# A graph network on one core: the three stages over the nodes rebuilt in unrolled batches of four tiles

**Profile.** How to read it: one execution, slowest core, us unless ns; L and a number is a source line. 1 busy time by engine, 2 the same in 40 slices (tenths; PEclk the granted TensorE clock), 3 DMA queues, 4 the chain that set the end, 5 groups by cost and what they waited for, 6 DMA issues and landing times. The chain is left out here.

```text
span 2315.6 us, 52831 instructions
## 1 busy us (share of the span) xinstructions
PE 1755.0 (76%) x14630; PEld 1208.8 (52%) x14630; DVE 1750.4 (76%) x6288; ACT 1323.0 (57%) x1879; POOL 1417.7 (61%) x1421
## 2 busy tenths in 40 slices
PE   2568878875787887599967888787878787887842
PEld 1445555544554554455435666555656555655642
DVE  4368988975788888733358888888888888888867
ACT  0168888873787887524335455455554554545556
POOL 3057777771777777600167777777777777777600
PEclk9998999995999999869768888898898898889976
DMA  2201000001001000012144444444444444444401
GB/s 37 65 14 16 14 14 14 14 14 17 14 14 15 14 14 14 18 34 77 54 122 127 120 128 127 121 125 125 125 129 121 129 124 127 128 123 129 112 16 40
DMA packets 150063, 161.28 MB, mean 70 GB/s; under 512 B 75095, under 2 KB 124838, under 8 KB 149926
## 3 DMA queue, kind: packets, MB, share of 16 engines
q0 software_dynamic: 56576, 125.79, 21.6%
q1 hardware_dynamic: 93350, 34.17, 5.8%
HBM read 147.79 MB, written 12.06 MB: 69 GB/s over the span
## 5 line engine op out<-in xcount | busy, mean ns | idle before, releaser
L689 POOL DMA_INDIRECT rows<-tab_x,idx x784 | 774.9, 988 | 280.7 <-issue 231.5
L898 ACT CAST counts<-banks 128x700 bf16<-128x700 f32 x972 | 649.1, 791 | 127.5 <-PE banks L866 120.6
L866 PE MATMUL banks<-comp_hot,lo_hot 128*128 128x350 bf16 x1944 | 472.4, 332 | 128.7 <-DVE comp_hot L907 112.3
L689 POOL DMA_INDIRECT rows<-tab_p,idx x296 | 302.6, 1022 | 170.5 <-issue 89.0
L907 DVE TENSOR_SCALAR comp_hot<-wide,comp 128x700 bf16<-128x700 f16 x972 | 392.1, 403 | 0.0
L689 POOL DMA_INDIRECT rows<-tab_h,idx x296 | 301.8, 1020 | 140.0 <-issue 89.6
L1405 PE MATMUL banks<-WQ,eaT 32*128 32x289 f32 x1568 | 229.1, 490 | 199.2 <-DVE s L1495 197.9
L1495 DVE TENSOR_TENSOR s<-rows,banks 128x578 f32<-128x578 f32 x392 | 279.4, 753 | 112.4 <-DMA rows<-tab_x,idx 89.1
L1509 DVE SCALAR_TENSOR_TENSOR hid<-s,rstd,be1b 128x256 f32<-128x256 f32 x784 | 341.1, 477 | 0.0
L1461 ACT ACTIVATE hid<-hid 128x1024 f32<-128x1024 f32 x196 | 207.2, 1057 | 180.4 <-DVE hid L1509 180.4
L906 DVE TENSOR_SCALAR lo_hot<-iota,lo 128x128 bf16<-128x128 bf16 x972 | 262.7, 270 | 54.2 <-issue 50.9
(11 more groups left out here) (269 smaller groups left out, 1893.3 us busy)
## 6 DMA issues: line engine op xcount, KB each, us to landing
ebuf<-in_edge_attr SPq DMA_DIRECT2D x98, 128.0 KB
rows<-tab_x,idx POOLq DMA_INDIRECT x784
n_xc<-in_x SPq DMA_DIRECT2D x12, 448.0 KB, 3.8
rows<-tab_p,idx POOLq DMA_INDIRECT x296, 2.4
rows<-tab_h,idx POOLq DMA_INDIRECT x296, 2.4
tab_x<-n_tab SPq DMA_DIRECT2D x7, 578.0 KB, 3.6
tab_x<-n_tab SPq DMA_DIRECT2D x7, 433.5 KB, 3.6
idx<-in_src SPq DMA_DIRECT2D x172, 4.0 KB, 1.8
```

The source lines that it names most:

```text
L689: nc.gpsimd.indirect_dma_start(out=rows[u][:, j, :], out_offset=None, in_=table[:, :], in_offset=bass.IndirectOffsetOnAxis(ap=idx[u][:, j: ...
L866: last = nc.tensor.matmul(Z[slot][:, b * 512:b * 512 + HB], lo_hot[oh][:], comp_hot[oh][:, b * HB:(b + 1) * HB], start=True, stop=True)
L898: nc.scalar.copy(to.rearrange("p (b a) w -> p b a w", b=2), of.rearrange("p b (a w) -> p b a w", w=W)).then_inc(f_act, 1)
```

**Old kernel.**

- median of 3 runs: 2320.05 us (2307.6 to 2324.79)
- the profiled execution: time, span: 2317.34 us, 2315.6 us
- mean granted clock of TensorE: 0.87
- PE busy / PE weight loads: 1755.0 us (76%) / 1208.8 us (52%)
- DVE busy: 1750.4 us (76%)
- ACT busy: 1323.0 us (57%)
- POOL busy: 1417.7 us (61%)
- DMA: 161.28 MB, mean 70 GB/s

**Reference program.**

```python
x = layernorm(x + L0(x))          # two mean-aggregating graph convolutions, 128 -> 16 -> 128
x = layernorm(x + L1(x, edge))    # a message network over the edges, then a node update

# L0
mean = segment_sum(x[src], dst) / max(deg, 1)
h   = relu(mean @ W1 + b1 + x @ R1)               # 16 columns
L0  = (segment_sum(h[src], dst) / max(deg, 1)) @ W2 + b2 + h @ R2
# L1
m   = gelu(layernorm(concat(x[src], edge) @ W1 + b1) * g1 + be1)   # 256 columns
agg = segment_sum(m @ W2 + b2, dst)
u   = concat(x, agg) @ Wu + bu
L1  = gelu(layernorm(u) * gu + beu) + x
```

**Change tried.**

`hidden_stage`: TensorE reads `sums` directly for all 49 tiles, in three parts to three pairs of banks. VectorE works on 8, 20 and 21 tiles at once, writes the table without a copy, and writes h times the degree, and the degree. These are transposed and placed in rows 64 to 80 of the second half of `sums`, under the 49 rows that the second pass fills.

`x1_stage`: one product of 81 rows per tile gives the aggregation, h @ R2 and b2, all times the degree, and VectorE multiplies by the inverse degree and adds x, which was loaded during the preparation. x1 is normalised by GpSimd, which takes the power -0.5 itself, and its transpose is kept for all tiles. The table needs one product of 288 columns per tile in place of two of 416 and 256; the scaling by g1, which was in the weights, is a multiplication by VectorE after it, and the squares are taken before it.

`update_stage`: TensorE also computes x1 @ Wu, the bias and the degree's part, which `x1_stage` computed and kept before, and reads `sums` directly. GpSimd takes the power and the shifts of both layer norms and adds beu; ScalarE applies the first norm from PSUM.

All three are unrolled, in 13 batches of up to 4 tiles with three buffers in the last two stages. The buffers of L0 alone are freed before `x1_stage`. The bias is split in bf16 parts by GpSimd during the first node stage, which else is unchanged. In this cut, removed lines are left out, since the functions above show them.

```diff
+SWR2 = sb("SWR2", [KZ, C])
+b2Wu = sb("b2Wu", [1, C])
+WAX = sb("WAX", [C, QW])
+Wua = sb("Wua", [C, C])
+g1x = sb("g1x", [P, QW])
+bias = sb("bias", [PARTS, QW + C], bf16)
+ones3 = sb("ones3", [PARTS, P], bf16)
+rowA = sb("rowA", [P, QW + C])
...
+            for k in range(PARTS):
+                sp.dma_start(SWR2[k * H0:(k + 1) * H0, :], A["L0_W2"]).then_inc(s_wc, 16)
+            sp.dma_start(SWR2[HZ:HZ + H0, :], A["L0_R2"]).then_inc(s_wc, 16)
+            sp.dma_start(SWR2[HZ + H0:KZ, :], A["L0_b2"][None, :]).then_inc(s_wc, 16)
...
+            sp.dma_start(x1s[:, 0:NT - 1, :],
+                         x[0:(NT - 1) * P, :].rearrange("(t p) c -> p t c", p=P)).then_inc(s_keepx, 16)
...
+BATCH = 4
+NBT = -(-NT // BATCH)
+tiles_in = lambda m: range(BATCH * m, min(BATCH * m + BATCH, NT))
+many = lambda tab, a, n: tab[a * P:(a + n) * P, :].rearrange("(t p) c -> p t c", p=P)
...
+                for a, n, z in PART:
+                    for k in range(n):
+                        last = nc.tensor.matmul(zbanks[z][:, k * 32:k * 32 + H0 + 1],
+                                                sums[0:TC, 0, (a + k) * P:(a + k + 1) * P], S[:], start=True,
+                                                stop=True)
+                    last.then_inc(s_m, 1)
...
+                    pe.wait_ge(s_hd, done[m])
+                    b, k = divmod(m, 4)
+                    if b == 3:
+                        pe.wait_ge(s_read, 1)
+                    w = 32 * len(tiles_in(m))
+                    last = nc.tensor.transpose(
+                        banks[TURN[b]][0:w, k * P:(k + 1) * P],
+                        hdz[:, m * BATCH:m * BATCH + w // 32, :].rearrange("p t c -> p (t c)"), ident[:])
+                    if k == 3 or m == NBT - 1:
+                        last.then_inc(s_T, 1)
...
+                    act.wait_ge(s_T, b + 1)
+                    n = min(16, NT - 16 * b)
+                    to = sums[HZ:KZ, 1, 16 * b * P:(16 * b + n) * P].rearrange("p (t c) -> p t c", c=P)
+                    for q in range(min(n, BATCH)):
+                        of = banks[TURN[b]][32 * q:32 * q + H0 + 1, 0:-(-n // BATCH) * P]
+                        nc.scalar.copy(to[:, q::BATCH, :], of.rearrange("p (t c) -> p t c", c=P))
...
+        PA, PT, PB = (0, 1), (2, 3), (4, 5, 6, 7)
...
+            def z_products(pe, m):
+                need(pe, s_u, m - 1)
+                for k, t in enumerate(tiles_in(m)):
+                    last = nc.tensor.matmul(banks[PA[m % 2]][:, k * C:(k + 1) * C], sums[0:KZ, 1, t * P:(t + 1) * P],
+                                            SWR2[:], start=True, stop=True)
+                last.then_inc(s_A, 1)
+            def turn(pe, m):
+                pe.wait_ge(s_x1, m + 1)
+                need(pe, s_Tsb, m - 1)
+                for k, t in enumerate(tiles_in(m)):
+                    last = nc.tensor.transpose(banks[PT[m % 2]][:, k * P:(k + 1) * P], x1s[:, t, :], ident[:])
+                last.then_inc(s_T, 1)
+            def table_products(pe, m):
+                pe.wait_ge(s_Tsb, m + 1)
+                for t in tiles_in(m):
+                    to = banks[PB[t % 4]][:, 0:QW]
+                    need(pe, s_sq, t - 3)
+                    need(pe, s_g, t - 3)
+                    nc.tensor.matmul(to, ones3[:], bias[:, 0:QW], start=True, stop=False)
+                    nc.tensor.matmul(to, x1T[:, t, :], WAX[:], start=False, stop=True).then_inc(s_B, 1)
+            @block.tensor
+            def _(pe):
+                z_products(pe, 0)
+                z_products(pe, 1)
+                for m in range(NBT):
+                    turn(pe, m)
+                    if m + 2 < NBT:
+                        z_products(pe, m + 2)
+                    if m > 0:
+                        table_products(pe, m - 1)
+                table_products(pe, NBT - 1)
+            def front(v, m):
+                u, n = m % D, len(tiles_in(m))
+                v.wait_ge(s_A, m + 1)
+                need(v, s_x1, m - D + 1)
+                for k, t in enumerate(tiles_in(m)):
+                    last = nc.vector.scalar_tensor_tensor(
+                        out=us[u][:, k, :], in0=banks[PA[m % 2]][:, k * C:(k + 1) * C], scalar=invdeg[:, t:t + 1],
+                        in1=x1s[:, t, :], op0=ALU.mult, op1=ALU.add)
+                last.then_inc(s_u, 1)
+                v.wait_ge(s_u, m + 1)
+                for k in range(n):
...
+            def scale_table(v, m):
+                need(v, s_st[m % D], 16 * (m // D))
+                for k, t in enumerate(tiles_in(m)):
+                    v.wait_ge(s_sq, t + 1)
+                    nc.vector.tensor_tensor(out=tabs[m % D][:, k, 1:RW], in0=banks[PB[t % 4]][:, 0:QW], in1=g1x[:],
+                                            op=ALU.mult).then_inc(s_g, 1)
+            @block.vector
+            def _(v):
+                for m in range(NBT + D):
+                    if m < NBT:
+                        front(v, m)
+                    if m >= D:
+                        scale_table(v, m - D)
+            @block.gpsimd
+            def _(pool):
+                nc.gpsimd.tensor_copy(rel[:], rel0[:])
+                nc.gpsimd.tensor_copy(base[:], base0[:])
+                pool.wait_ge(s_deg, 16)
+                for m in range(NBT):
+                    u, n = m % D, len(tiles_in(m))
+                    pool.wait_ge(s_var, m + 1)
+                    nc.gpsimd.tensor_scalar(rstds[u][:, 0:n], ags[u][:, 0:n, 1], EPS, None,
+                                            ALU.add).then_inc(s_rstd, 1)
+                    pool.wait_ge(s_rstd, 2 * m + 1)
+                    nc.gpsimd.tensor_tensor(out=rstds[u][:, 0:n], in0=rstds[u][:, 0:n], in1=halfs[:, 0:n],
+                                            op=ALU.pow).then_inc(s_rstd, 1)
+                    pool.wait_ge(s_rstd, 2 * m + 2)
+                    for k, t in enumerate(tiles_in(m)):
+                        last = nc.gpsimd.tensor_scalar(x1s[:, t, :], us[u][:, k, :], ags[u][:, k, 0:1],
+                                                       rstds[u][:, k:k + 1], ALU.subtract, ALU.mult)
+                    last.then_inc(s_x1, 1)
+                    first = BATCH * m * P
+                    nc.gpsimd.memset(sums[:, 1, first:SUMW if m == NBT - 1 else first + BATCH * P], 0.0)
+                def keep_turned(m):
+                    n = len(tiles_in(m))
+                    act.wait_ge(s_T, m + 1)
+                    nc.scalar.copy(x1T[:, BATCH * m:BATCH * m + n, :], tiles(PT[m % 2], n, P)).then_inc(s_Tsb, 1)
+                def squares(m):
+                    need(act, s_st[m % D], 16 * (m // D))
+                    for k, t in enumerate(tiles_in(m)):
+                        act.wait_ge(s_B, t + 1)
+                        nc.scalar.activation(junk[:, k, :], banks[PB[t % 4]][:, 0:H1], ACT.Square,
+                                             accum_out=tabs[m % D][:, k, 0:1]).then_inc(s_sq, 1)
+                for m in range(NBT):
+                    keep_turned(m)
+                    if m > 0:
+                        squares(m - 1)
+                squares(NBT - 1)
...
+                for m in range(NBT):
+                    need(pe, s_z, m - 3)
+                    for k, t in enumerate(tiles_in(m)):
+                        to, at = banks[m % 4][:, k * C:(k + 1) * C], slice(t * P, (t + 1) * P)
+                        nc.tensor.matmul(to, ones3[:], bias[:, QW:QW + C], start=True, stop=False)
+                        nc.tensor.matmul(to, degrow[:, at], b2Wu[:], start=False, stop=False)
+                        nc.tensor.matmul(to, x1T[:, t, :], Wua[:], start=False, stop=False)
                         for h in range(HH):
+                            last = nc.tensor.matmul(to, sums[:, h, at], W2Wu[:, h, :], start=False,
+                                                    stop=h == HH - 1)
+                    last.then_inc(s_A, 1)
...
+            def first_moments(v, m):
+                u, n = m % D, len(tiles_in(m))
+                v.wait_ge(s_A, m + 1)
+                for k in range(n):
+                    last = nc.vector.bn_stats(sts[u][:, k, :], banks[m % 4][:, k * C:(k + 1) * C])
...
+            def by_gamma(v, m):
+                u, n = m % D, len(tiles_in(m))
+                v.wait_ge(s_z, m + 1)
+                nc.vector.tensor_tensor(out=ws[u][:, 0:n, :], in0=ws[u][:, 0:n, :], op=ALU.mult,
+                                        in1=gub[:, :].unsqueeze(1).broadcast_to((P, n, C))).then_inc(s_mg, 1)
+            def second_moments(v, m):
+                u, n = m % D, len(tiles_in(m))
+                v.wait_ge(s_gelu, m + 1)
+                need(v, s_y, m - D + 1)
+                nc.vector.scalar_tensor_tensor(out=u2s[u][:, 0:n, :], in0=x1s[:, BATCH * m:BATCH * m + n, :],
+                                               scalar=2.0, in1=ws[u][:, 0:n, :], op0=ALU.mult,
+                                               op1=ALU.add).then_inc(s_u2, 1)
...
+            @block.vector
```

(197 more changed lines are left out.)

465 lines of the change are left out of this document (89 added, 376 removed).

**Outcome.** Faster: a run takes 2.5% less time than it did.

With the change the kernel takes 2255.65 us in the median (2253.05 to 2261.75), beside 2313.82 us (2306.4 to 2324.79) for the kernel before in the same comparison: the ratio is 0.9749 (95% interval 0.9698 to 0.9800). It is about 58 us faster, a little over half of the 108 us that were forecast, and the time lies outside the forecast range.

What follows compares the result with a forecast made beforehand. TensorE was taken to bound the x1 stage and, as busiest engine, the rebuilt update stage. 2320 - 78 (x1) - 30 (update) - 3 (hidden) gave about 2210 us; predicted 2212 us, between 2180 and 2250.

Steps and rivals of the forecast that it cites:

- falling by 30: Update stage: without table reloads and with three buffers the busiest engine sets it, making it 82 us, 30 less.
- eight f32 passes a tile: Update stage, TensorE: eight f32 passes instead of four, which took 35.2 us for 196, so about 70 us.
- the forecast 82: Update stage: about 70 us of TensorE passes plus 12 for fill and final store.
- the way to slower: GpSimd's short dependent power steps per batch: at 16 us (x1) and 15 (update), stages of 220 and 210 us, kernel 2440.
- 78 were forecast: x1 stage: less TensorE work per tile brings it near 118 us with some waits, 78 less.
- the forecast's 62 us at half clock: x1 stage: some 17 tiles in 62 us at low clock, the other 32 in 47 us, the end 6.
- the forecast of less than 1 us a tile: x1 stage: GpSimd's time per tile, estimated below 1 us.
- 3 were forecast: Hidden stage: still 98 passes at half clock, 22.02 us; the copies behind them leave a gain of some 3 us.
- the extra load of x: Preparation: it has waits enough to take the added load of x.

**Why the prediction was half right.**

**The main cause.** The change made the kernel only 58 us faster and not 108, because the rebuilt update stage went from 102.9 to 136.5 us instead of falling by 30; 18.5 us that the x1 stage gave beyond its forecast hid a part of that. The one-row f32 product of the update stage (the degree times a folded bias, once per tile) holds TensorE at 1.2 GHz: granted clock 0.50, 2.33 us a tile, 49 tiles, 114 us busy without a gap. With that product spread over 128 rows, 127 of them zero, the clock was 1.00 in the middle of the stage, a tile took 1.24 us, the stage 95.9 us and the kernel 2211.65 us. With full operands in this product and in the 3-row bf16 product of the bias, a tile took 1.00 us, the stage 91.0 us and the kernel 2204.97 us. The same kind of one-row product added to the kernel before cost it 35 us in this stage (102.9 to 138.0), work and clock together, at a clock of 0.50. Why the 3-row product does not hold the clock and the one-row product does is open: they differ in type and time as well.

**The step that failed.** The prediction priced eight f32 passes a tile from the four before, 35.2 us for 196 passes, and so from a stage whose mean granted clock was 0.70; that gave about 70 us. That is 1.44 us a tile, with the clock of the old stage taken over for the new one without a reason. Measured were 114 us, 2.33 a tile. The number of passes was not what failed: with the degree product on 128 rows TensorE did the same passes in 64.95 us, less than the forecast 70. What failed is the clock: in that variant the first tiles, still at 1.2 GHz, took 2.22 us each, and the later ones 1.24:

```profile
2118.69 0.28 PE L1548 MATMUL banks<-bias,ones 3*128 3x128 bf16 x1
...
2120.91 0.28 PE L1548 MATMUL banks<-bias,ones 3*128 3x128 bf16 x1
...
2125.31 0.22 PE L1548 MATMUL banks<-bias,ones 3*128 3x128 bf16 x1
...
2126.55 0.23 PE L1548 MATMUL banks<-bias,ones 3*128 3x128 bf16 x1
```

Of the 1.09 us a tile between one row and 128, the thin form by itself is 0.11 (2.33 - 2.22) and the clock 0.98 (2.22 - 1.24).

The Trainium skill, in "TensorE: Matmul & The Clock Gate", section "What's actually happening", says that the throttled state is the default and that activity releases the throttle. This trace agrees only if activity is not busy time: TensorE was busy without a gap for 114 us and stayed at 1.2 GHz.

The step had a second, smaller error. The 30 us were taken from a stretch of 113 us that begins in the third pass; from the 102.9 us of the stage itself, the forecast 82 would have been 21 less.

**The bound behind it.** The forecast gave the update stage 82 us, of which TensorE was to set 70. The four variants in which the clock rose gave 87.1 to 95.9 us, and there TensorE alone no longer sets the time: with the degree product on 128 rows it and GpSimd were busy about as long (64.95 and 64.42 us), and with full operands in both products TensorE was busy 51.45 us and GpSimd 64.49; it was done at about 2169 us there and the stage ran to 2201.4. A batch of four tiles cost GpSimd 5.8 us in that last kernel:

```profile
2141.99 1.04 POOL L1605 TENSOR_TENSOR n_rstd<-n_rstd,halfs 128x4 f32<-128x4 f32 x1
...
2143.59 1.27 POOL L1623 TENSOR_TENSOR n_w<-n_w,beub 128x512 f32<-128x512 f32 x1
2144.94 0.23 POOL L1603 TENSOR_SCALAR n_rstd<-n_ag 128x4 f32<-128x4 f32 x1
2145.25 1.53 POOL L1605 TENSOR_TENSOR n_rstd<-n_rstd,halfs 128x4 f32<-128x4 f32 x1
```

These are the four short steps, taken twice, of 0.23, 1.04 or 1.53 (the power), 0.20 and 0.24 us, the addition of beu with 1.27, and the gaps between them. The prediction named these steps as the way to slower, at 15 us a batch; they were never near that. In the changed kernel itself, with the clock held, GpSimd was idle for half of the stage.

That the kernel with the wide product comes to 2211.65 us, next to the forecast 2212, is partly luck: its update stage took 95.9 us and not 82, and its x1 stage 97.6 and not 118.

**The x1 stage.** Here the mechanism was right and the gain larger: from 197.3 to 100.8 us, 96.5 less, where 78 were forecast. The forecast had 2.8 us a tile at 1.2 GHz and 1.4 at 2.4. The trace has 8.99 us and 4.96 us per batch of four, 2.25 and 1.24 a tile, and the clock rose at about 1020 us. So the forecast's 62 us at half clock, 47 at full clock and 6 for the end became 51, 42 and 8. The moment of the rise is not fixed: with the same code in this stage it came about 42 us into the stage in one of the variants and 60 us in another, and the stage took 97.0 and 105.0 us. TensorE was busy without a gap before the clock rose, here for the 20 us from 1000 us on. What sets the moment was not tried. One batch on GpSimd there, in the timeline of the changed kernel:

```profile
1034.83 3.13 POOL L1236 TENSOR_SCALAR x1s<-n_u,n_ag,n_rstd 128x128 f32<-128x128 f32 x4
1037.90 0.52 POOL L1240 MEMSET sums<- 128x512 f32 x1
1038.40 0.23 POOL L1229 TENSOR_SCALAR n_rstd<-n_ag 128x4 f32<-128x4 f32 x1
1038.71 1.04 POOL L1232 TENSOR_TENSOR n_rstd<-n_rstd,halfs 128x4 f32<-128x4 f32 x1
```

These take about 4.9 us, as much as TensorE at full clock: the normalisation of a tile costs GpSimd 0.78 us, so the forecast of less than 1 us a tile in all, for which it gave no row, was too low (1.2). TensorE was busy 42.00 of 42.00 us from 1020 us on, and GpSimd 19.25 of the 20 us from 1030 to 1050: there the stage has two engines near their limit.

**The small terms.** The hidden stage gave 6.8 us where 3 were forecast; its 98 passes still took 21.09 us, at half clock as before, now without gaps between them. The preparation hid the extra load of x, as forecast: the first pass ends only 1.4 us later. The second pass, which the change does not touch, took 403.6 us in the trace of the change and 396.4 before; in the trace of the kernel before with the product added it took 400.6, and in the four traces of variants of the changed kernel 400.3 to 405.4. The two kernels overlap, so at least a part of the 7.2 us is scatter between executions; whether a few of them belong to the change is not shown.

**What to carry to other kernels.**

When work is moved onto TensorE, price it at both clock levels and look at the rows of each product: a bias or a rank-one term as an f32 product of one row, once per tile of a few other passes, kept the engine at half speed for the whole stage. Put such a term on 128 rows with zeros, which brought this kernel from 0.9749 to 0.9616 of the time before, and see whether the granted clock rises. Putting it into a product that is there already was not tried. Then look for the engine that is bound next, here GpSimd with its chain of short steps.

**What the runs showed that was not expected.**

- TensorE was busy without a gap and held at 1.2 GHz for 114 us, with a one-row f32 product (two of nine passes of a tile). The clock rose to 2.4 GHz with the same product over 128 rows, even with 127 of them zero.
- A 3-row bf16 product per tile did not hold the clock, but at 2.4 GHz a tile took 1.24 us with it and 1.00 us with a 128-row product of the same form in its place.
- With the same code in the x1 stage, the clock rose about 42 us into it in one trace and 60 us in another, and the stage took 97.0 and 105.0 us.
- The power -0.5 of four columns takes GpSimd 1.04 us in the x1 stage and 1.04 to 1.53 us in the update stage; of one column it takes 0.58 us (in the last batch).
